# Macaron block on eight cores: an order of steps for each engine, pads as steps of their own, experts in eleven pieces

### What does this kernel compute?

```python
x = x + 0.5 * moe(layernorm(x))           # router 128-512-512-8, top 2 of 8 experts, 40 slots each, 128-512-128
x = x + window_attention(layernorm(x))    # 16 query heads, 4 key heads of 8, window of 128 to each side, softmax
x = x + 0.5 * moe(layernorm(x))           # the same weights
x = x + 0.5 * gated(layernorm(x))         # silu(x @ gate.T) * (x @ up.T), then down; 384 wide, int32 weights / 127
x = x + resonance_attention(layernorm(x)) # q, k of unit length; (0.5 + 0.5 * tanh(15 * (q.k - 0.27))) * gate_q * gate_k
x = x + 0.5 * gated(layernorm(x))         # the same weights
```

### What does the change do?

Each engine gets a string of its own in `ORDER`, one hexadecimal digit for each turn: 0 to 3 are the streams, 4 the preparation of the weights, 5 the experts, 6 to 9 the steps `share_t`, and a to d GpSimd's pads of the four streams. An engine's string holds only the steps in which it has a part. The experts become eleven pieces for each of the two rounds. The pads become seven kinds of steps with waits of their own; the zeros of kT (`blank_keys`) now wait for the split of the router's weights only. `slotT` moves to the tile qT, behind the quantised weights. `AT_START` goes from 3 to 9, and `EXTRA` from 110 constant matmuls at 47 steps to one at one step.

```diff
+PIECES = E + SKEW + 1
...
-MERGE = (
-    ("0040303444310013002133213321121103100332020131220021223112322132"),
-    ("402002213021440201230132001300310310030110201011010011033130013313331223211221303213312330210223"
-     "1002103221113022320123021300233121123023120301021133321300233223232213122003122"),
-    ("103110103101011010030311203313310122113211130023110020320010222032003310321311230322133310002322"
-     "322303222312022320123232"),
-)
-
-AT_START = 3
-EXTRA = {("router1", 0, 0): 1, ("norm_t", 3, 0): 8, ("router2", 0, 0): 5, ("prefix", 2, 0): 2,
-         ("dispatch", 3, 0): 1, ("dispatch", 1, 0): 2, ("experts", 0, 0): 1, ("combine", 0, 0): 3,
-         ("norm_t", 2, 1): 2, ("qkv", 2, 0): 1, ("stack_t", 0, 0): 3, ("norm_t", 1, 1): 2,
-         ("row_max", 0, 1): 2, ("row_max", 0, 4): 2, ("stack_t", 1, 0): 4, ("window", 2, 1): 3,
-         ("norm_t", 0, 2): 1, ("router2", 0, 4): 1, ("prefix", 3, 1): 1, ("logits_sum", 2, 1): 1,
-         ("prefix", 2, 1): 1, ("experts", 0, 1): 3, ("slots", 0, 1): 1, ("combine", 3, 1): 1,
-         ("gate_up", 1, 0): 3, ("down", 0, 0): 4, ("qkv1", 1, 0): 2, ("slots", 2, 1): 2,
-         ("norm_t2", 0, 0): 6, ("norm_t", 3, 3): 3, ("gate_up", 3, 0): 4, ("down", 3, 0): 1,
-         ("split1", 1, 0): 1, ("stack1_t", 1, 0): 4, ("combine", 2, 1): 2, ("resonance", 1, 1): 2,
-         ("resonance", 1, 2): 1, ("split1", 0, 0): 2, ("norm_t", 2, 3): 4, ("resonance", 0, 1): 4,
-         ("resonance", 0, 3): 2, ("resonance", 2, 0): 1, ("project1", 1, 0): 1, ("resonance", 3, 7): 1,
-         ("norm_t", 3, 4): 6, ("gate_up", 1, 1): 1, ("down", 1, 1): 1}
+ORDER = {
+    "tensor": ("0010030301333320323111101321022212210263255555555555709023830101023001300130021002101003300110011001"
+               "1033201031303113123223112211222133123122013322330232031221320230212311132033213313022130223022032125"
+               "5555555555719316038102121000311330013132111111002001020011233230033103030332022332230122232220312210"
+               "123232"),
+    "scalar": ("5400441300003133332032111113022222114063225555555555570932801003311321200000000002101111331111133231"
+               "2203322330322001221232001111333322133302222211003322555555555571930681210013130110332111100112001030"
+               "011132230033030032233233322022222220311232"),
+    "gpsimd": ("01a32d31d0021320daa312bbcccb000000000111111111033332233122333222223231020213130bbb1aa021310aa03ddd23"
+               "dccc22b013c2"),
+    "vector": ("0040100144134323003301123332224331110031130002221122262321555545555555479000038333011112200030221000"
+               "0211331111113303303032222222201101100311123300322231113320332231111030322203223022032155555555555791"
+               "1613831001023101010032012333131011111111123000000000002322233333333332120202222222220031011333023122"
+               "120123223"),
+}
+
+AT_START = 9
+EXTRA = {("qkv1", 0, 0): 1}
...
-PREPARE = (["split_router1", "split_router2", "split_router2", "small_router3"],
-           ["dequantise", "split_gate_up", "gains"], [])
+PREPARE = ["split_router1", "split_router2", "split_router2", "small_router3", "dequantise", "split_gate_up", "gains"]
+
+
+def pieces(i):
+
+    return ([2] if i < E else []) + (["a"] if i >= SKEW and (i - SKEW) % EG == 0 and i < E + SKEW else [])
+
+
+def hidden_use(k, e):
+
+    return "experts", 0, k * PIECES + e, 0
+
+
+def output_use(k, g):
+
+    i = g * EG + SKEW
+    return "experts", 0, k * PIECES + i, int(i < E)
...
-def schedule():
-
-    seen, out, stretches = {}, [], [[]]
-    for step in ROUND_STEPS:
-        if step == "experts":
-            stretches.append([])
-        else:
-            stretches[-1] += [step] * PARTS.get(step, 1)
-    for k, steps in enumerate(stretches):
-        if k:
-            out.append(("experts", 0, k - 1))
-            out += [("share_t", s, k - 1) for s in range(STREAMS)]
-        sequences = [steps] * STREAMS + [PREPARE[k]]
-        at = [0] * len(sequences)
-        for turn in MERGE[k]:
-            s = int(turn)
-            step = sequences[s][at[s]]
-            at[s] += 1
-            s = s % STREAMS
-            n = seen.get((step, s), 0)
-            seen[(step, s)] = n + 1
-            out.append((step, s, n))
-        assert at == [len(one) for one in sequences], at
+PADS = ["blank_keys", "pad_heads", "pad_values", "pad_keys1", "pad_values1", "pad_queries1", "add_bias"]
+def schedule(engine, names):
+
+    stream = [step for step in ROUND_STEPS if step in names and step not in ("experts", "share_t")
+              for _ in range(PARTS.get(step, 1))]
+    sequences = [stream] * STREAMS + [[step for step in PREPARE if step in names]] \
+        + [["experts"] * (2 * PIECES) if "experts" in names else []] \
+        + [["share_t"] * 2 if "share_t" in names else []] * STREAMS + [[step for step in PADS if step in names]] * STREAMS
+    at, seen, out = [0] * len(sequences), {}, []
+    for turn in ORDER[engine]:
+        one = int(turn, 16)
+        step = sequences[one][at[one]]
+        at[one] += 1
+        s = one if one < STREAMS else 0 if one < STREAMS + 2 else (one - STREAMS - 2) % STREAMS
+        n = seen.get((step, s), 0)
+        seen[(step, s)] = n + 1
+        out.append((step, s, n))
+    assert at == [len(one) for one in sequences], (engine, at)
     return out
...
-        slotT = k_flat[:, 0:E * NSB * CAP].rearrange("p (e b c) -> p e b c", e=E, b=NSB)
+        slotT = q_flat[:, 3 * FH:3 * FH + E * NSB * CAP].rearrange("p (e b c) -> p e b c", e=E, b=NSB)
...
-                        pe.wait_ge(heads_padded[s], 4)
+                        pe.wait_ge(keys_blank, STREAMS)
...
-                for step, s, n in STEPS:
-                    if step in todo:
-                        times = EXTRA.get((step, s, n), 0)
-                        if times:
-                            first = E // EG if step == "experts" else 0
-                            wait_free(pe, step, s, n, first)
-                            constants_matmuls(cols(step, s, n, first, 0, PSF), times)
-                        todo[step](s, n)
+                for step, s, n in ON_ARRAY:
+                    times = EXTRA.get((step, s, n), 0)
+                    if times:
+                        wait_free(pe, step, s, n, 0)
+                        constants_matmuls(cols(step, s, n, 0, 0, PSF), times)
+                    todo[step](s, n)
...
-                def pad_queries(s, n):
+                def blank_keys(s, n):
+
+                    pool.wait_ge(split_done["rW1"], 1)
+                    pool.wait_ge(split_done["rW2"], 2)
+                    pool.memset(kT[s][:, :, :].bitcast(F32), 0.0).then_inc(keys_blank, 1)
+
+                def pad_heads(s, n):
+
+                    wait_read(pool, "logits_sum", s, 0, 0)
+                    pool.memset(qs[s][:, :, :, USED:PART].bitcast(F32), 0.0).then_inc(heads_padded[s], 1)
+                    pool.memset(ks[s][:, :, 0:KV, USED:USED + 1].bitcast(F32), 1.0).then_inc(heads_padded[s], 1)
+                    pool.memset(ks[s][:, :, 0:KV, USED + 1:PART].bitcast(F32), 0.0).then_inc(heads_padded[s], 1)
+
+                def pad_values(s, n):
+
+                    wait_full(pool, "combine", s, 0, 0)
+                    pool.memset(v0[s][:, :, :, 0:2 * HD], 0.0).then_inc(values_padded[s], 1)
+                    pool.memset(v0[s][:, :, :, 3 * HD:3 * HD + 1], 1.0).then_inc(values_padded[s], 1)
+                    pool.memset(v0[s][:, :, :, 3 * HD + 1:WIDE], 0.0).then_inc(values_padded[s], 1)
+
+                def pad_keys1(s, n):
+
+                    wait_read(pool, "logits_sum", s, 1, 0)
+                    for i, part in enumerate(THRESHOLD_PARTS):
+                        pool.memset(ks[s][:, :, :, USED + i:USED + i + 1].bitcast(F32), -part) \
+                            .then_inc(heads_padded[s], 1)
+                    pool.memset(ks[s][:, :, :, BIASED:PART].bitcast(F32), 0.0).then_inc(heads_padded[s], 1)
+
+                def pad_values1(s, n):
+
+                    wait_full(pool, *hidden_use(1, (s + 1) * E // STREAMS - 1))
+                    pool.memset(v1[s], 0.0).then_inc(values_padded[s], 1)
+
+                def pad_queries1(s, n):
+
+                    wait_full(pool, "down", s, 0, 0)
+                    pool.memset(qs[s][:, :, :, USED:PART].bitcast(F32), 1.0).then_inc(heads_padded[s], 1)
+
+                def add_bias(s, n):
 
                     pool.wait_ge(xn_ready[s], NORMS[TWICE + 1])
-                    pool.memset(qs[s][:, :, :, USED:PART].bitcast(F32), 1.0).then_inc(heads_padded[s], 1)
-
-                def add_bias(s):
-
                     pool.tensor_tensor(x[s][:, :, :], x[s][:, :, :], W["bo1"][:, None, :].to_broadcast([P, NT, C]),
                                        ALU.add).then_inc(bias_added[s], 1)
-
-                def pads_of_window():
-
-                    for s in reversed(range(STREAMS)):
-                        pool.memset(qs[s][:, :, :, USED:PART].bitcast(F32), 0.0).then_inc(heads_padded[s], 1)
```

(129 more changed lines are left out.)

### What did one profiled run look like?

One profiled execution on the slowest core, in us unless ns is written; L12 is line 12 of the kernel. 1 busy time (PEld: TensorE's weight loads), 2 busy tenths in 40 slices (PEclk: granted clock), 3 DMA queues, 4 the chain that ended last, 5 costly groups with the idle time before them and its releaser, 6 DMA issues.

```text
span 333.5 us, 6912 instructions; the slowest of 8 cores (330.5 to 333.5 us)
## 1 busy us (share of the span) xinstructions
PE 318.5 (96%) x2561; PEld 251.4 (75%) x2561; DVE 209.8 (63%) x625; ACT 179.4 (54%) x384; POOL 99.3 (30%) x245
## 2 busy tenths in 40 slices
PE   5999998999899999999999999999999999999995
PEld 3899878998675445454898979998788686765795
DVE  3865685347788777336666765347868465574685
ACT  3545522265675465988827333262344758779621
POOL 4110238122201332445111109401356461650000
PEclk9999999999999999999999999999999699999999
DMA  6992000000000000000000000000000000000011
GB/s 137 339 299 102 1 0 3 2 0 1 2 0 2 0 3 0 2 0 2 2 1 2 2 0 2 1 3 0 2 1 0 2 0 3 2 0 3 2 32 34
DMA packets 2049, 8.25 MB, mean 25 GB/s; under 512 B 224, under 2 KB 992, under 8 KB 1760
## 3 DMA queue, kind: packets, MB, share of 16 engines
q1 hardware_dynamic: 2016, 7.81, 7.8%
HBM read 7.28 MB, written 0.52 MB: 23 GB/s over the span
## 4 chain that ended last, share of the span: by engine, by line
PE 81%; DVE 9%; ACT 4%; DMA 3%; issue 2%; SPq 0%; POOL 0%; DVEq 0%; ACTq 0%
PE psum L558 6%; PE psum L937 6%; PE psum L561 6%; PE psum L559 6%; PE psum L659 5%; PE psum L671 5%; PE psum L929 5%; PE psum L797 5%; PE psum L743 5%; PE psum L781 4%; PE psum L546 4%; PE psum L538 3%; PE psum L912 3%; DMA kT<-w_router_dram 3%; PE psum L698 3%; DVE hid L1652 2%
## 5 line engine op out<-in xcount | busy, mean ns | idle before, releaser
L1621 DVE TENSOR_REDUCE big_r<-psum 128x4 fp32r<-128x1024 f32 x32 | 38.0, 1222 | 15.5 <-PE psum L750 15.2
L1248 POOL TENSOR_TENSOR rstd<-var_eps,minus_half 128x2 f32<-128x2 f32 (+1 forms) x24 | 18.0, 754 | 89.1 <-DVE var_eps L1398 88.9
L937 PE MATMUL psum<-ones_r 128*128 128x512 f32 x113 | 40.8, 458 | 1.1 <-POOL warm_in L1210 1.1
L558 PE MATMUL psum<-big_r,rW_halves 128*128 128x256 f32 x128 | 37.1, 289 | 0.2 <-DVE rW_halves L1455 0.2
L559 PE MATMUL psum<-big_r,rW_halves 128*128 128x256 f32 x128 | 35.8, 279 | 0.0
L561 PE MATMUL psum<-big_r,rW_halves 128*128 128x256 f32 x128 | 35.7, 279 | 0.0
L1108 ACT ACTIVATE hid<-psum 128x1024 f32<-128x1024 f32 x24 | 24.6, 1027 | 3.2 <-PE psum L781 2.4
L937 PEld LDWEIGHTS psum<-ones_r 128*128 128x128 f32 x113 | 21.2, 209 | 5.3 <-issue 1.1
L558 PEld LDWEIGHTS psum<-big_r,rW_halves 128*128 128x128 f32 x128 | 24.1, 188 | 1.1 <-issue 0.8
L743 PE MATMUL psum<-kT_r,qT_r 128*128 128x512 f32 x64 | 22.8, 438 | 1.6 <-issue 1.0
L559 PEld LDWEIGHTS psum<-big_r,rW_halves 128*128 128x128 f32 x128 | 24.1, 188 | 0.0
(11 more groups left out here) (214 smaller groups left out, 801.2 us busy)
## 6 DMA issues: line engine op xcount, KB each, us to landing
w_expert<-w_expert_dram SPq DMA_DIRECT2D x2, 2048.0 KB, 18.2
kT<-w_router_dram SPq DMA_DIRECT2D x2, 512.0 KB, 8.9
qT<-w_quantised_dram SPq DMA_DIRECT2D x1, 576.0 KB, 21.7
w_dense<-w_dense_dram SPq DMA_DIRECT2D x1, 544.0 KB, 21.5
out_dram<-x SPq DMA_DIRECT2D x4, 128.0 KB, 2.5
x<-x_dram SPq DMA_DIRECT2D x1, 384.0 KB, 5.5
kT<-w_router_dram SPq DMA_DIRECT2D x1, 256.0 KB, 4.1
x<-x_dram SPq DMA_DIRECT2D x1, 128.0 KB, 2.4
```

The source lines that it names most:

```text
L558: pe.matmul(o, weights[0], high, start=start, stop=False)
L937: pe.matmul(out, ones_r[:, :], ones_r[:, None, :].to_broadcast([P, PSF // P, P]), start=True, stop=True, skip_group_check=True)
L1248: pool.tensor_tensor(rstd[s][:, 0:rows, :], var_eps[s][:, 0:rows, :], minus_half[:, 0:rows, :], ALU.pow) \
L1621: dve.tensor_reduce(qs[s][:, t, 4 * m:4 * m + 4, USED:USED + 1], cols("row_max", s, n, 0, 0, 2 * PSF).rearrange("p (g k) -> p g k", g=KV), ...
```

### How long did it take before?

| | |
|---|---|
| time, median of 3 | 336.26 us (336.16 to 336.61) |
| profiled execution, its time | 335.32 us |
| profiled execution, its span | 333.5 us, slowest core; the others 330.5 to 332.6 us |
| granted TensorE clock, by core | 0.988 to 1.000 |
| TensorE busy | 318.5 us |
| VectorE busy | 209.8 us (63%) |
| ScalarE busy | 179.4 us (54%) |
| GpSimd busy | 99.3 us (30%) |
| longest wait in total | GpSimd's `rstd` for VectorE's `var_eps`, 88.9 us, 18 times |

### Faster or slower?

The kernel now needs 0.91% more time.

The kernel became slower: 339.33 us (338.64 to 339.88) against 336.24 us (335.90 to 336.61), a ratio of 1.0091 with a 95% interval of 1.0076 to 1.0105.

What follows compares the result with a forecast made beforehand. TensorE was taken to set the end, busy for 96% of the span and 81% of the chain. A third of the at most 24 us freed from constant matmuls counted as gain: 336.3 - 8 = 328 us, range 317 to 339 us.

Steps and rivals of the forecast that it cites:

- The step that failed: GpSimd's pads and slots' inputs: moving them is worth little, unless memsets come in front of the square roots VectorE awaits.
- The gain: Constant matmuls on TensorE: 103 fewer free at most about 24 us; a third, 8 us, counted as gained.
- The way to the other side: Gaps stay idle, clock falls: three 20 us stretches at 0.8 cost 15 us against 8 us, 343 us; slower 0.22.
- The lower clock: Granted clock in idle gaps: no loss in the 328 us, about 5 us per 20 us stretch only in the 343 us.
- The experts' block: Experts' matmuls: dense already, staying almost in one piece, so nothing gained there.
- Two readings of the kernel before: Constant matmuls: 80 to 100 us among the densest stretches with 16; ten stand right ahead of the chain's VectorE and ScalarE steps.

### Why was the prediction wrong?

The forecast was 328 us, from 336 us, by letting other work into places where constant matmuls had stood; the kernel took 339.3 us, 0.9% more than before, just outside the range of 317 to 339 us and on the other side.

**The main cause is one wait.** The change made GpSimd's zeros of kT a step of its own and then placed those of streams 1 and 2 behind two late square roots, at 88 and 89 us, and let every stream wait for all four parts by one counter. TensorE sat idle for 5.96 us ahead of the first scores of the window attention, and on the slowest core its clock was then at its lower level for parts of the next 28 us (granted clock 0.79, then 0.88). With the zeros moved to 20 us in GpSimd's order and nothing else changed the kernel took 330.8 us, 8.5 us less (8.1 us by the ratios to the kernel before, timed beside each). With the zeros left late, and each stream waiting for its own part only, it took 330.6 us. So late zeros and a shared counter are both needed for the loss, and either repair removes it. The idle time accounts for 5.4 us (5.96 less the 0.54 us left when it is repaired); the lower clock for 1.4 to 4.2 us by core, from 20.0 to 22.8 us for a stretch that took 18.6 us with the zeros early. With 26 constant matmuls in the wait, so that only the clock behind it was repaired, on five cores of eight, the kernel took 336.8 us, 2.5 us less.

**The step that failed** was the first of the prediction: that moving the pads (the constant columns and zeros that GpSimd writes) is worth little, because GpSimd has no part in the chain, and matters only if its memsets come in front of its square roots. That looked at one direction alone. The memsets came *behind* square roots. An engine that is 30% busy and off the chain can still put 5.4 us of waiting into the chain, and 8.5 us into the time, if its queue holds back something small that many wait for. The Trainium skill says in "PSUM — Partial Sum Buffer", section "Engine vs sequencer instructions", that the queues of ScalarE, VectorE and GpSimd are strict FIFO. The trace agrees: the zeros, which wait only for split weights that were there at 16 us, ran at 88.13 us, right behind the square root that began at 87.48 us. GpSimd's string in the diff had it in plain sight: `d a a 3 1 2 b b c c c b`, with the first b and the first c, the zeros of streams 1 and 2, only after the square roots `3 1 2`, and `wait_ge(keys_blank, STREAMS)` where the old code waited by stream.

**The gain was mis-sized too, though that is not the main miss.** A third of 24 us, 8 us, was counted for freed matmuls and free orders. In the old order the constant matmuls' removal was worth 1.9 us (334.0 us); the new orders and the rest of the change, with the zeros repaired, another 3.2 us (330.8 us); together 5.1 us against 335.9 us for the kernel before, timed beside them. The late zeros then took 8.5 us back. Which part of the 3.2 us belongs to the strings, and which to the pieces of the experts or the place of `slotT`, was not tried. The profiles say where it arose. By the median of the eight cores, against the old order without constant matmuls, the kernel with early zeros took 4.4 us less from the first experts' matmul to the first scores of the window (36.0 to 31.7 us) and 1.9 us less from there to the first weighted values. It then took 2.9 us more up to the experts of the second round (91.7 to 94.6 us), on every core, and 2.3 us more up to the first weighted values of the resonance. Why those two stretches became longer stays open.

**The way to the other side was right in kind.** It held that gaps would stand idle and the clock fall in them, and gave 343 us. The mean clock did fall, from 0.988 to 1.000 by core to 0.937 to 0.969. The Trainium skill's "TensorE: Matmul & The Clock Gate", section "HAM oscillation — how this bites in real kernels", describes such a course for a kernel that waits for transfers: TensorE waits, its clock is throttled, and the next work starts cold. The trace agrees at 92.11 us, where two matmuls took 1.19 us instead of 0.70 us. But the gap was not one that constant matmuls had filled: with all 113 put back, the wait was again 5.96 us and the kernel took 349.4 us. And the old order, robbed of them, ran at a mean clock of 0.97 and was 1.9 us faster. The mean clock tells what TensorE did, not what the end waits for.

**The lower clock was put at nothing in the 328 us**, and it took time in a second place, which neither repair of the zeros removes. From 262 to 282 us the kernel after had a granted clock of 0.66 on seven cores and 0.74 on the eighth; with the zeros early it was 0.76 to 0.88. What that costs is seen in the kernel with the filled wait. From the first weighted values of the resonance to the end, one of its cores took 66.1 us, with a clock of 0.97 from 264 to 330 us; the other seven, at 0.90 to 0.92, took 68.7 to 69.4 us, as did the cores of the kernel after (68.8 to 69.3 us). So the lower clock there costs some 3 us, as far as one core of one execution shows it; no run tried to win it back by itself.

**The experts' block** stayed dense, as forecast: 17.6 us from its first to its last matmul, before and after. It was not where the time went, though its first matmul came later (at 53.5 to 55.5 us by core, against 52.4 to 53.6 us).

Two readings of the kernel before were slips without effect on the forecast's sum. With 16 constant matmuls the stretch from 80 to 100 us was called the second densest, but the first 20 us held 17. And ahead of the place where the chain goes on through VectorE and ScalarE stand fifteen of them, from 241 to 246 us, not ten.

### What carries over to other kernels?

When each engine gets an order of its own, look at each small, early-ready step in it, and at what stands ahead of it in that queue, above all on the idlest engine; a memset with all that it waits for there belongs ahead of anything that waits for another engine. Let a consumer wait for the part that it reads: one counter over four parts makes the latest the time of all. Constant matmuls belong to the order that they were placed for; measure them again with every new one, by time and not by granted clock.

### What was not expected of the hardware?

- An idle stretch of TensorE of 5.96 us, at the same place on all eight cores, was followed by a loss of 1.4 us on one core and 4.2 us on another (20.0 to 22.8 us for work that took 18.6 us at the upper level). The slowest core makes the time, so the worst of eight counts.
- Filling the wait with matmuls did not guard the stretch behind it on every core: on three of eight the clock fell later, at 106 to 120 us (0.88 on core 6), and the same work took 20.1 us instead of 18.6 us.
- A mean granted clock of 0.98 to 1.00 by core went with 341.6 us, one of 0.96 to 0.97 with 330.8 us, in kernels that differ in their constant matmuls only, 113 against 10.
